# Router logits ahead of the third routed tile in TensorE's order

## Chip, cores, metric

One core of one Trainium2 chip. The metric is device time of one launch in microseconds. The kernel before takes 2915.3 us, the median of three runs (2914.86 to 2924.31).

## What is computed

The reference is a small model: image patches and text tokens are embedded (32 sequences of 165 tokens, 256 channels), followed by a time-mixing and channel-mixing layer, a layer of eight experts that each pick their tokens, and a second block. The change lies in the second block, which in short is

```python
normed = (x - mu) * rsqrt(var + 1e-5) * ln_g + ln_b
q, k, v, beta = split(normed @ w_qkvb + b_qkvb);  beta = sigmoid(beta);  k = k / norm(k)
# for each time step, 16 heads of 16 channels
S = S + outer(beta * (v - S k), k);   o = S q
x = x + o @ w_out + b_out
# each token takes its best expert of eight
probs  = softmax(xn @ router_w.T + router_b);  e = argmax(probs)
x = x + (xn @ expert_w[e].T + expert_b[e]) * probs[e]      # xn: x, normed again
```

## The kernel before

Three phases follow each other: tokens and the first layer, the experts, and `phase_delta`, the second block, to which everything here belongs. All engines' programs are written out by hand and meet through semaphores.

**Tiles.** The 165 time steps are cut into 14 chunks of 12 (the last has 9). A chunk is 12 steps x 32 sequences = 384 rows, three tiles of 128 rows. In the recurrence the partitions are 32 sequences x 4 groups of heads, and one step works on a state of 128 x 1024.

**Bodies.** `schedule` runs, on every engine, body 0 to body 15. Body c prepares chunk c+1 (norm and projections), runs the recurrence of chunk c (`delta`), does the attention output, second norm and router of chunk c-1 (`post`), and applies the experts to chunk c-2 (`routed`). Bodies 3 to 10 are four turns of a hardware loop with two bodies each; the others are written out. In bodies 2 to 12 all four stages are there. Body 13 has no preparation, body 14 no recurrence either, body 15 only `routed`.

**TensorE's order in a full body** (`body` in the tensor block, its end is in the listing): `weights` (turns the expert weights), routed tile 0, `post_a` (turns the attention rows, multiplies by `w_out`), `prep_chunk` (turns and projects the next chunk), reduction 0 of the retrieval products (`reduce_steps`, 32 instructions at L1608), routed tile 1, reduction 1, routed tile 2, `post_b` (turns the normed rows `dd`, multiplies by the router's matrix), reduction 2. A routed tile turns the rows weighed for each of eight experts in four pairs (L1541), which ScalarE copies to `xt` (L1707), and multiplies each pair by its experts' matrices, adding up in `py` (L1548). `post_b` interleaves: turn 0, turn 1, product 0, turn 2, product 1, product 2. Its products go to columns 256 to 279 of `py`, the bank in whose first half the routed tiles are added up; for this, routed tile 2 of body 14 waits for `s_ls` (logits less their maximum, the last read of these columns).

**ScalarE's order in a full body:** copy of the turned weights, weighing of tile 1 (eight instructions at L1699), routed tile 0, attention rows, norm and projections of the next chunk, routed tile 1 (with the output copy at L1710 and the output DMA at L1716), weighing of tile 2, `keys_and_betas` (L1662 to L1667), `norm_d` (the second norm, L1628), routed tile 2, evacuation of the three turned tiles (L1743), the router's exponentials (L1745), `keys_and_betas_end` (L1672 to L1676), weighing of the next tile 0, two output evacuations of the recurrence (L1756).

**VectorE's order:** the 12 recurrence steps (L1827 to L1836) with the statistics between them, then `router_a` (maximum L1877, subtraction L1878), `keys_end` (L1860, normed keys into PSUM, needed by the next step), `router_b` (L1882 to L1890, ending with the expert weights `wm`). In the bodies without a recurrence it also weighs the last chunk's rows (L1930).

`pt` are two PSUM banks for turned tiles; turned rows use the first 256 of their 512 columns. The free half of `pt[1]` takes reduction 2; the free half of `pt[0]` is unused.

Of the kernel before, what the change touches and what calls it, by code (L numbers as in the profile page):

```python
# [16 lines left out]
B, T, C = 32, 165, 256  # L17
# [14 lines left out]
E8 = 8  # L32
# [1078 lines left out]
NT3 = CH // TT  # L1111
# [32 lines left out]
def phase_delta(nc, A, s_turn, acc_rows, proj_rows, o_rows, out):  # L1144
# [5 lines left out]
    with ctx:  # L1150
# [6 lines left out]
        def pb(name, shape):  # L1157
            return ctx.enter_context(nc.psum_tensor("d_" + name, shape, fp32))
# [52 lines left out]
        pk = pb("pk", [128, 1024])  # L1211
        kn = pk[:, 0:CH * HD].rearrange("p (t n) -> p t n", n=HD)
        rk, ks = (pk[:, a:a + n] for a, n in ((CH * HD, HD), (CH * HD + HD, CH * HH)))
        py, po = pb("py", [128, 512]), pb("po", [128, 512])

        s_ld2, s_bld = sem("late_loads"), sem("bias_load")
# [201 lines left out]
        def _(pe):  # L1418
# [47 lines left out]
            def post_a(k):  # L1466
                pe.wait_ge(s_otl, k.of(16 * NT3, 16 * NT3))

                def turn_tile(i):
                    if i < 2:  # L1470
                        pe.wait_ge(s_oev, k.of(2, 2))

                        if k.it is None and k.off == 0:
                            pe.wait_ge(s_nte, 2 * NT3)
                        else:
                            pe.wait_ge(s_dte, k.of(NT3, 0))
                    else:
                        pe.wait_ge(s_ote, k.of(NT3, 1))
                    transposes(pt[i % 2], otm[:, i, :], s_ott)

                def multiply_tile(i):
                    pe.wait_ge(s_ote, k.of(NT3, i + 1))
                    wait(pe, s_woe, k.of(NT3, i))
                    if i == 0:
                        wait(pe, s_ls, k.of(1, 0))
                        wait(pe, s_oe, k.of(NT3, -NT3 + 1))
                    product(py[:, 0:C], ott[i], wout, B_OUT, C).then_inc(s_wo, 1)

                staggered(turn_tile, multiply_tile)

            def post_b(k, prep, ahead):
                def turn_tile(i):
                    if i < 2:
                        if prep:
                            pe.wait_ge(s_nte, k.of(NT3, 2 * NT3 + 2 + i))
                        else:
                            pe.wait_ge(s_ote, k.of(NT3, NT3))
                    else:
                        pe.wait_ge(s_dte, k.of(NT3, 1))
                    pe.wait_ge(s_ddn, k.of(NT3, i + 1))  # L1500
                    transposes(pt[i % 2], dd[k.par][:, i, :], s_dtt)

                def multiply_tile(i):
                    pe.wait_ge(s_dte, k.of(NT3, i + 1))
                    if i == 0:
                        pe.wait_ge(s_woe, k.of(NT3, NT3))
                        wait(pe, s_oe, k.of(NT3, -ahead))
                    return product(py[:, C + i * E8:C + (i + 1) * E8], dtile[i], wrt, B_RT, E8)

                turn_tile(0)  # L1510
                turn_tile(1)
                multiply_tile(0)
                turn_tile(2)
                multiply_tile(1)
                multiply_tile(2).then_inc(s_lg, 1)

            def prepared(k):

# [11 lines left out]
            def routed_tile(k, i, post, prep):  # L1530
# [24 lines left out]
                wait(pe, s_oe, k.of(NT3, i))  # L1555
                if i == 1 and post:
                    pe.wait_ge(s_woe, k.of(NT3, 2 * NT3))
                if i == 2 and post:
                    pe.wait_ge(s_ls, k.of(1, 2))
                V.matmul(py[:, 0:C], ident[:], h3[k.par][:, i, :], start=True, stop=False)  # L1560
                pe.wait_ge(s_fe, k.of(BANKS, 1))
                V.matmul(py[:, 0:C], wt[:, i, :], eb[:], start=False, stop=False)
# [7 lines left out]
            def body(c, prep, delta, post, routed, loads=True):  # L1570
# [13 lines left out]
                    routed_tile(c + (-2), 1, post, prep)  # L1584
                if prep:
                    reduce_steps(c, 1)
                if post and not delta:
                    post_b(c + (-1), prep, 1)
                if routed:
                    routed_tile(c + (-2), 2, post and not delta, prep)  # L1590
                if post and delta:
                    post_b(c + (-1), prep, 0)
                if delta and not prep:
                    reduce_steps(c, 1)
                if delta:
# [18 lines left out]
        def _(act):  # L1614
# [103 lines left out]
            def body(c, prep, delta, post, routed, loads=True):  # L1718
# [15 lines left out]
                    keys_and_betas(c + 1)  # L1734
                if post:
                    norm_d(c + (-1))
                if routed and not (post and not delta):
                    routed_tile(c + (-2), 2)
                if post:
                    k = c + (-1)  # L1740
                    for i in range(NT3):
                        act.wait_ge(s_dtt, k.of(NT3, i + 1))
                        V.activation(dtile[i][:].rearrange("p c n -> p (c n)"), pt[i % 2][:, 0:C], ACT.Copy).then_inc(s_dte, 1)  # L1743
                    act.wait_ge(s_ls, k.of(1, 1))
                    V.activation(ex[:], lgs[:], ACT.Exp).then_inc(s_ex, 1)  # L1745
                if routed and post and not delta:
                    routed_tile(c + (-2), 2)
                if prep:
                    keys_and_betas_end(c + 1)
                if post and delta:  # L1750
# [16 lines left out]
        def _(dve):  # L1767
# [104 lines left out]

            def router_a(k):
                l_rt.start(k)
                lg = py[:, C:C + NT3 * E8].rearrange("p (i e) -> p i e", e=E8)
                dve.wait_ge(s_lg, k.of(1, 1))
                l_rt.then(V.tensor_reduce(mx[:], lg, AX.X, ALU.max))  # L1877
                V.tensor_tensor(lgs[:], lg, over8(mx[:]), ALU.subtract).then_inc(s_ls, 1)  # L1878
# [128 lines left out]
```

## Time and profile before

| | |
|---|---|
| median of three runs | 2915.3 us |
| profiled execution | 2924.49 us, its span 2922.7 us |
| mean granted TensorE clock | 0.853 |
| TensorE products busy | 2339.0 us, 80% |
| VectorE busy | 1730.0 us, 59% |
| ScalarE busy | 1046.1 us, 36% |
| GpSimd busy | 820.3 us, 28% |

The span is that of one execution under the hardware profiler; busy shares are means over three phases of different kinds. A granted clock of 1 is 2.4 GHz, 0.5 is 1.2 GHz. The line L1548 (routed products) has 11% of the chain that ended last, more than any other line.

### The profile page before, as it was taken

How to read it: one execution, taken by the hardware profiler on the slowest of the kernel's cores; microseconds unless marked ns; L12 is line 12 of the kernel's file. 1: busy time of each engine (PE TensorE's matmuls, PEld its weight loads, DVE VectorE, ACT ScalarE, POOL GpSimd, SP SyncE). 2: the span in 40 equal slices, each digit the busy share in tenths (PEclk: the TensorE clock that was granted, in tenths of full speed). 3: DMA queues.
4: the chain of work that ended last, by engine and by line, in shares of the span. 5: the costliest groups of instructions: out<-in, count | busy, mean ns of one | idle time of the engine just before them, and what ended most of it. 6: DMA issues, size and time to landing. Idle time of an engine off the chain costs nothing. (4 is left out here: it accounts for less than half of the span.)

```text
span 2922.7 us, 28872 instructions
## 1 busy us (share of the span) xinstructions
PE 2339.0 (80%) x9134; PEld 1631.9 (56%) x9134; DVE 1730.0 (59%) x2270; ACT 1046.1 (36%) x1974; POOL 820.3 (28%) x709
## 2 busy tenths in 40 slices
PE   4888888888887417999982578889888898888988
PEld 3555555555554206666650346567665666656776
DVE  4666666566656375000002998877787777887731
ACT  2554445445544101222211123344333443344432
POOL 0121111111211005242421554443443434444320
PEclk6888888888988755999996778989888898899999
DMA  2000000000000100132313122112221122211200
GB/s 81 14 14 13 22 18 13 13 19 20 13 13 19 73 0 19 48 93 63 81 17 104 49 60 63 44 36 64 54 63 36 43 63 54 63 36 47 57 16 9
DMA packets 105329, 119.19 MB, mean 41 GB/s; under 512 B 35096, under 2 KB 95593, under 8 KB 102940
## 3 DMA queue, kind: packets, MB, share of 16 engines
q1 hardware_dynamic: 88264, 101.93, 12.3%
q0 software_dynamic: 11520, 10.85, 2.2%
q10 hardware_dynamic: 5460, 5.41, 0.6%
q8 instruction: 38, 0.62, 0.1%
q14 instruction: 47, 0.39, 0.0%
HBM read 68.60 MB, written 49.52 MB: 40 GB/s over the span
## 5 line engine op out<-in xcount | busy, mean ns | idle before, releaser
L1401 POOL TENSOR_TENSOR d_mqp<-d_state,d_qkvb 128x1024 f32<-128x1024 f32 x165 | 394.7, 2392 | 646.3 <-DVE d_state L1836 612.0
L289 POOL TENSOR_TENSOR tmp<-tmp 128x330 f32<-128x330 f32 x128 | 135.5, 1073 | 835.3 <-ACT tmp L538 835.3
L1548 PE MATMUL d_py<-d_wex,d_xt 128*128 128x256 f32 x1344 | 335.9, 401 | 35.8 <-ACT d_xt L1707 35.8
L1548 PEld LDWEIGHTS d_py<-d_wex,d_xt 128*128 128x128 f32 x1344 | 258.1, 200 | 84.8 <-ACT d_xt L1707 50.7
L1830 DVE TENSOR_REDUCE d_pk<-d_mk 128x64 f32<-128x1088 f32 x165 | 213.7, 1295 | 15.5 <-POOL d_mk L1384 1.4
L1836 DVE TENSOR_TENSOR d_state<-d_state,d_outer 128x1024 f32<-128x1024 f32 x165 | 202.1, 1225 | 11.7 <-POOL d_mqp L1401 5.9
L1827 DVE TENSOR_TENSOR d_mk<-d_state,d_pk 128x1024 f32<-128x1024 f32 x165 | 200.4, 1214 | 12.8 <-issue 8.7
L1833 DVE TENSOR_TENSOR d_outer<-d_u,d_pk 128x1024 f32<-128x1024 f32 x165 | 201.3, 1220 | 5.7
L1608 PE MATMUL d_po<-d_mqp,d_ident 128*128 128x256 f32 x896 | 199.7, 381 | 1.8 <-POOL d_mqp L1401 1.8
L1432 PE MATMUL d_pj<-d_wqkvb,d_nt 128*128 128x512 f32 x336 | 195.9, 711 | 0.0
L1608 PEld LDWEIGHTS d_po<-d_mqp,d_ident 128*128 128x128 f32 x896 | 171.2, 191 | 31.3 <-issue 6.0
L1707 ACT ACTIVATE d_xt<-d_pj 128x512 f32<-128x512 f32 x168 | 95.0, 590 | 251.8 <-PE d_pj L1541 251.7
L948 PE MATMUL e_pd<-e_w,e_hid 128*110 128x256 f32 x768 | 182.9, 393 | 0.0
L1095 DVE TENSOR_SCALAR e_oo<-e_pd,e_ckept 110x256 f32<-110x256 f32 x48 | 23.2, 483 | 266.9 <-PE e_pd L948 266.9
L373 PE MATMUL ps<-m,wck 128*128 128x330 f32 x512 | 164.8, 450 | 0.7 <-ACT tmp L538 0.7
L948 PEld LDWEIGHTS e_pd<-e_w,e_hid 128*110 128x110 f32 x768 | 133.6, 179 | 46.0 <-issue 16.6
L382 PE MATMUL ps<-tmp,wcv 128*128 128x330 f32 x512 | 155.1, 440 | 0.0
L935 PE MATMUL e_pu<-e_yt,e_w 128*128 128x330 f32 x512 | 145.6, 446 | 0.0
L838 POOL DMA_INDIRECT acc_rows<-e_oo,e_cidx x48 | 76.3, 1590 | 232.8 <-issue 201.0
L1608 PE MATMUL d_pt<-d_mqp,d_ident 128*128 128x256 f32 x448 | 122.6, 441 | 22.6 <-POOL d_mqp L1401 22.6
L1699 ACT ACTIVATE d_xw<-d_dd,d_wm 128x256 f32<-128x256 f32 x312 | 128.6, 494 | 32.8 <-DVE d_wm L1890 23.5
L373 PEld LDWEIGHTS ps<-m,wck 128*128 128x128 f32 x512 | 100.6, 198 | 51.2 <-issue 7.2
(267 smaller groups left out, 3969.9 us busy)
## 6 DMA issues: line engine op xcount, KB each, us to landing
proj_rows<-d_pr SPq DMA_DIRECT2D x42, 512.0 KB, 2.6
d_qkvb<-proj_rows SPq DMA_DIRECT2D x56, 384.0 KB, 6.6
e_w<-in_w SPq DMA_DIRECT2D x8, 1028.0 KB
e_w<-in_w SPq DMA_DIRECT2D x8, 1024.0 KB
d_h<-acc_rows SPq DMA_DIRECT2D x42, 128.0 KB
o_rows<-d_o SPq DMA_DIRECT2D x56, 96.0 KB, 2.1
d_otm<-o_rows SPq DMA_DIRECT2D x42, 128.0 KB, 2.2
out_dram<-d_outb ACTq DMA_DIRECT2D x41, 128.0 KB
```

The costliest lines, as they stand in the source:

```text
L373: last = V.matmul(ps[s][:, 2 + f % 2, 0:NP], wck[:, c, f * 128:(f + 1) * 128], compc(tl[s]["m0"], c), start=c == 0, stop=c == CT - 1)
L382: last = V.matmul(ps[s][:, m, 0:NP], wcv[:, f, m * 128:(m + 1) * 128], hidden(s, f), start=f == 0, stop=f == FT - 1)
L935: last = V.matmul(pu[:, k % 3, 0:NP], w1[s][:, c * F1 + f * 128:c * F1 + (f + 1) * 128], yt[s][:, c, g * NP:(g + 1) * NP], start=c == 0, s ...
L948: last = V.matmul(pd[0:ROWT, j, 0:C], hid[g][:, f, j * ROWT:(j + 1) * ROWT], w2[s][:, f, :], start=False, stop=f == FT - 1)
L1401: V.tensor_tensor(out, heads(S[:]), along_i(D[c.par][:, t, 0:HD]), ALU.mult).then_inc(s_mq, 1)
L1432: last = V.matmul(out, x[:, c, :], w[:, c, :], start=False, stop=c == CT - 1)
L1548: last = V.matmul(py[:, 0:C], xt[q % 2][:, n // CT, c, :], wex[:, c, e * C:(e + 1) * C], start=False, stop=q == 3 and n == 2 * CT - 1)
L1608: last = V.matmul(out, ident[:], x[:, :, j, :], start=j == 0, stop=j == DH - 1)
L1827: l_step.mark(V.tensor_tensor(mk[t % 2][:, :, 0:DH].rearrange("p (h i) j -> p h i j", h=HH), heads(S[:]), along_i(k), ALU.mult))
L1830: V.tensor_reduce(rk, mk[t % 2][:], AX.X, ALU.add).then_inc(s_rk, 1)
L1833: l_step.then(V.tensor_tensor(heads(ou[:]), u[:].rearrange("p (h i) -> p h i", h=HH).unsqueeze(3).broadcast_to([128, HH, DH, DH]), along_i ...
L1836: V.tensor_tensor(S[:], S[:], ou[:], ALU.subtract).then_inc(s_st, 1)
```

## The change

In TensorE's order `post_b` now stands ahead of routed tile 2 in every body that has both. Inside `post_b` all three turns come first, then one wait for the third evacuation, then the three products. The logits go to columns 256 to 279 of `pt[0]` (`lgp`) instead of `py`. The wait for `s_ls` of the chunk before moves, in `post_a`, from the first product to the first turn; routed tile 2 no longer waits for `s_ls`. In ScalarE's order the three evacuations now precede routed tile 2, and the exponentials stand behind it in every body, also in body 14, where they stood ahead of it. VectorE reads the logits from their new place, and its order stays.

```diff
+        lgp = pt[0][:, C:C + NT3 * E8]
@@ post_a
                 def turn_tile(i):
+                    if i == 0:
+                        wait(pe, s_ls, k.of(1, 0))
...
                     if i == 0:
-                        wait(pe, s_ls, k.of(1, 0))
                         wait(pe, s_oe, k.of(NT3, -NT3 + 1))
@@ post_b
-                def multiply_tile(i):
-                    pe.wait_ge(s_dte, k.of(NT3, i + 1))
-                    if i == 0:
-                        pe.wait_ge(s_woe, k.of(NT3, NT3))
-                        wait(pe, s_oe, k.of(NT3, -ahead))
-                    return product(py[:, C + i * E8:C + (i + 1) * E8], dtile[i], wrt, B_RT, E8)
-
-                turn_tile(0)
-                turn_tile(1)
-                multiply_tile(0)
-                turn_tile(2)
-                multiply_tile(1)
-                multiply_tile(2).then_inc(s_lg, 1)
+                for i in range(NT3):
+                    turn_tile(i)
+                pe.wait_ge(s_dte, k.of(NT3, NT3))
+                for i in range(NT3):
+                    last = product(lgp[:, i * E8:(i + 1) * E8], dtile[i], wrt, B_RT, E8)
+                last.then_inc(s_lg, 1)
@@ routed_tile
-                if i == 2 and post:
-                    pe.wait_ge(s_ls, k.of(1, 2))
@@ TensorE's body
-                if post and not delta:
-                    post_b(c + (-1), prep, 1)
+                if post:
+                    post_b(c + (-1), prep)
                 if routed:
-                    routed_tile(c + (-2), 2, post and not delta, prep)
-                if post and delta:
-                    post_b(c + (-1), prep, 0)
+                    routed_tile(c + (-2), 2, False, prep)
@@ ScalarE's body
-                if routed and not (post and not delta):
-                    routed_tile(c + (-2), 2)
                 if post:
...
                         V.activation(dtile[i][:].rearrange("p c n -> p (c n)"), pt[i % 2][:, 0:C], ACT.Copy).then_inc(s_dte, 1)
+                if routed:
+                    routed_tile(c + (-2), 2)
+                if post:
                     act.wait_ge(s_ls, k.of(1, 1))
                     V.activation(ex[:], lgs[:], ACT.Exp).then_inc(s_ex, 1)
-                if routed and post and not delta:
-                    routed_tile(c + (-2), 2)
@@ router_a
-                lg = py[:, C:C + NT3 * E8].rearrange("p (i e) -> p i e", e=E8)
+                lg = lgp.rearrange("p (i e) -> p i e", e=E8)
```

## Rows read from the trace of the kernel before

**Rows 1.** VectorE's waits, 1560 to 2922 us: total us, times, longest

```profile
DVE d_mx L1877 <- PE d_py L1432: 116.3, 13, 16.9
```

**Rows 2.** Chain that ended last, 2263 to 2310 us: start, us, what

```profile
2286.33 0.49 ACT d_xt L1707
...
2294.95 0.39 ACT d_outb L1710
...
2296.10 0.39 ACT d_dt L1743
...
2298.94 8.58 PE d_pt L1608 x32
```

**Rows 3.** ScalarE's timeline, 2276 to 2312: start, us, instruction, idle before

```profile
2284.76 1.57 ACT L1628 ACTIVATE d_dd<-d_h,d_shift,d_rs 128x256 f32<-128x256 f32 x3
...
2297.57 0.38 ACT L1743 ACTIVATE d_dt<-d_pt 128x256 f32<-128x256 f32 x1 [0.81 <-PE d_pt L1425]
2299.47 0.22 ACT L1745 ACTIVATE d_ex<-d_lgs 128x24 f32<-128x24 f32 x1 [1.52 <-DVE d_lgs L1878]
...
2302.59 3.31 ACT L1699 ACTIVATE d_xw<-d_dd,d_wm 128x256 f32<-128x256 f32 x8 [1.75 <-DVE d_wm L1890]
2305.81 0.57 ACT L1756 ACTIVATE d_o<-d_po 128x512 f32<-128x512 f32 x1
2307.55 0.38 ACT L1756 ACTIVATE d_o<-d_pt 128x256 f32<-128x256 f32 x1 [1.17 <-PE d_pt L1608]
2307.88 0.48 ACT L1693 ACTIVATE d_wt<-d_pj 8x384 f32<-8x384 f32 x1
2308.27 3.29 ACT L1699 ACTIVATE d_xw<-d_dd,d_wm 128x256 f32<-128x256 f32 x8
```

**Rows 4.** TensorE's timeline: start and end of routed tile 1, start of tile 2

```profile
2266.97 1.04 PE L1541 MATMUL d_pj<-d_ident,d_xw 128*128 128x128 f32 x8
...
2276.88 0.38 PE L1608 MATMUL d_po<-d_mqp,d_ident 128*128 128x256 f32 x1
...
2283.79 1.04 PE L1541 MATMUL d_pj<-d_ident,d_xw 128*128 128x128 f32 x8
```

**Rows 5.** TensorE's timeline, 2294 to 2299.5: turn, products, third reduction

```profile
2297.11 0.42 PE L1425 MATMUL d_pt<-d_ident,d_dd 128*128 128x128 f32 x2
2297.46 0.17 PE L1430 MATMUL d_py<-d_brow,d_ones 3*128 3x8 bf16 x1
...
2298.11 0.17 PE L1430 MATMUL d_py<-d_brow,d_ones 3*128 3x8 bf16 x1
...
2298.79 1.20 PE L1608 MATMUL d_pt<-d_mqp,d_ident 128*128 128x256 f32 x2
```

**Rows 6.** Stretches, TensorE: from:to, length, busy (instructions), granted clock, DMA share, GB/s

```profile
2283.60:2286.80 3.20, 2.28 (x14) 1.00 0.00 0
...
2298.80:2302.10 3.30, 3.30 (x9) 0.52 0.00 0
2800.40:2807.00 6.60, 6.60 (x18) 0.50 0.00 0
```

**Rows 7.** TensorE's timeline, end of body 12: third reduction

```profile
2750.50 7.15 PE L1608 MATMUL d_pt<-d_mqp,d_ident 128*128 128x256 f32 x32
```

**Rows 8.** TensorE's timeline, body 13: routed tile 2, turns of `dd`, next reduction

```profile
2799.93 1.63 PE L1541 MATMUL d_pj<-d_ident,d_xw 128*128 128x128 f32 x8 [4.40 <-ACT d_xw L1699]
...
2813.18 0.60 PE L1425 MATMUL d_pt<-d_ident,d_dd 128*128 128x128 f32 x4
...
2816.97 8.84 PE L1608 MATMUL d_po<-d_mqp,d_ident 128*128 128x256 f32 x32
```

**Rows 9.** Body 14's chain (tile 2, expert weights); before them VectorE's router in body 13

```profile
2817.90 0.18 DVE L1882 TENSOR_REDUCE d_sm<-d_ex 128x3 f32<-128x24 f32 x1 [0.29 <-ACT d_ex L1745]
...
2819.40 0.18 DVE L1890 TENSOR_TENSOR d_wm<-d_mask,d_rc 128x24 f32<-128x24 f32 x1 [0.25 <-DVE d_mask L1888]
...
2873.45 1.80 PE d_pj L1541 x8
...
2887.82 0.19 DVE d_wm L1890
```

**Rows 10.** Stretches, TensorE: one loop body, and body 11

```profile
2190.00:2282.00 92.00, 81.66 (x334) 0.89 0.20 52
2558.00:2647.00 89.00, 79.09 (x334) 0.92 0.20 54
```

More of the change, by code:

```diff
@@ L1489, in post_a, with post_b @@
                 staggered(turn_tile, multiply_tile)
-            def post_b(k, prep, ahead):
+            def post_b(k, prep):
                 def turn_tile(i):
```

## Prediction

> **What bounds the kernel now.** I read four views in this order: the page's busy shares, the waits of VectorE over the last phase, the chain of work between 2263 and 2310 us, and the timelines of single engines there. The change touches only the last phase, a loop over 14 chunks of 12 time steps. I call the loop's passes bodies 0 to 15. In bodies 2 to 12 all stages overlap, and these eleven are alike.
>
> VectorE's wait list seems to justify the change: it waits 116.3 us in 13 places for the router's logits [rows 1]. The chain says that this wait is not what has to shrink. Near the end of a body it runs over TensorE's routed products, over ScalarE (weighing, norm, evacuation), then over the third routed tile from 2286.33 to 2294.95, the turn and product of the logits, and then TensorE's third reduction of 8.58 us until the next body starts [rows 2]. VectorE's recurrence is in that stretch only through the few router operations between the logits and the exponentials. So TensorE and ScalarE, handing each other work, set the period of 92.1 us; VectorE idles because it is ahead. A change of order is worth what it does to the start of the next body on those two.
>
> **The change, part by part, in a body of the loop.** At present TensorE turns the first two pairs of routed tile 2 while ScalarE is still busy with keys and norm. The evacuation of the first pair starts as soon as the norm is done, 2284.76 + 1.57 = 2286.33 [rows 2, 3]. So tile 2's first turns cost no time now. Afterwards the turns of the normed rows and the logits must come first, and they need the norm: that cover is gone.
>
> New order, step by step:
> - Norm rows done at 2286.33. The first two turns hide beside the norm's second and third row.
> - ScalarE evacuates the first turned tile, 0.38 [rows 3]; TensorE's third turn waits for that bank half: it starts at about 2286.8. From a turn's start to its evacuation is 2297.11 to 2297.57, 0.46 [rows 3, 5]. The third tile is evacuated from 2287.2 to 2287.6.
> - The change also puts all three products behind the third evacuation. One takes 2298.11 - 2297.46 = 0.65 [rows 5], three take 1.95: done at about 2289.6.
> - Routed tile 2 then runs whole, like tile 1, from 2266.97 to 2276.88, 9.91 us [rows 4]. TensorE is through at 2299.5; now it is through with everything ahead of the third reduction at 2298.79 [rows 5]: +0.7.
> - ScalarE's output copy starts 0.2 after tile 2's end, at 2299.7; copy and DMA issue take 1.15, as from 2294.95 to the next evacuation at 2296.10 [rows 2]. The exponentials start at about 2300.9, against 2299.47 now [rows 3]: **+1.4**. What is saved here, the dt evacuation and the maximum behind tile 2, is contained in this.
>
> What moves at no cost: the maximum and the subtraction on VectorE happen some ten us earlier, inside its idle time [rows 1], but the next VectorE step still needs ScalarE's inverse norm, which stays behind the exponentials. No DMA changes its number. The output DMA of tile 2 is issued from ScalarE a few us later, and nothing in the chain waits for it. The next body's first turn now waits for the subtraction of logits; its routed tile 0 waits already for expert weights computed after it, so this wait has long been met. GpSimd and SP keep their order.
>
> Hand-over to the next body: now the first weighing (2302.59 + 3.31 = 2305.90) has 1.65 to spare before ScalarE's evacuation that waits for the third reduction at 2307.55 [rows 3]. Afterwards it ends at 2307.3, then two output evacuations (one 0.38, the longer about 0.57) and the weight evacuation (0.39 until the next instruction) follow: the next weighing starts at 2308.6 instead of 2308.27 [rows 3]. **+0.3 per body**; on TensorE the +0.7 is more than repaid by the clock, as follows.
>
> **The clock.** In the present stretch before tile 2 TensorE is granted 1.00 (2.4 GHz), and after the logits, a stretch of short turns and 8-column products with a gap, it gets 0.52 (close to 1.2 GHz) from 2298.8 on [rows 6]. That makes the third reduction 8.58 [rows 2] instead of 7.15 in body 12 [rows 7], about 1.5 us. The change puts the same light work, with 1.5 us idle ahead of it (the second reduction ends just before 2283.79, the first normed row a third into the norm, at about 2285.3 [rows 3, 4]), before routed tile 2. I expect the low clock there instead. Its cost L is not in the trace for this place. It can't be a gain, since the clock is already full there. Low bound 0; the reduction pays 1.5; body 13, where tile 2 follows 4.40 us of idle time, runs 2799.93 to 2813.18, 13.25 instead of 9.91, so 3.3 [rows 8], at 0.50 [rows 6]; body 14, where tile 2 follows idle time and then the logits, takes 2873.45 to 2887.8, 14.35, so 4.4 [rows 9]. I take L = 2.0: a bit above the 1.5, as 1.5 us of idle is nearer to that case than to the 4.40. The third reduction gets its 1.5 back and ends before ScalarE has finished the first weighing, so ScalarE's path decides when the next body starts, and the gain doesn't reach it. **Per body 0.3 + 2.0 = 2.3; eleven bodies: 25.3.**
>
> The Trainium skill ("TensorE: Matmul & The Clock Gate", Part 4: PE-mode transpose) says that transposes don't count as activity for the clock. By it the turns between the routed products would hold the clock down longer than I take here; the trace's body 14 could be read so, tile 1 in the loop, all at 1.00, not.
>
> **Ends of the phase.** Body 1 has no routed tile, and VectorE is busy up to the logits: nothing. Body 13 (no preparation): logits after the norm, about 2799.8 + 4.9 plus 1 for the low clock = 2805.7, then tile 2 with 13.25 to 2819.0 against 2816.97 for the next reduction now; that reduction, 8.84 now, regains up to 1.7, so +1 taken (0.3 to 2). Body 14: TensorE already did the logits first, so its order gains nothing; its products now all wait for the third turn, +0.5. But the exponentials, which overlapped tile 2, now come behind it: after tile 2 (2887.8) come copy and DMA issue 1.0, exponentials to sum 0.25, then 2819.40 - 2817.90 = 1.5 to the expert weights, which now start at 2887.82 [rows 9]. +2.7, with the order **+3.2**, in full on the end.
>
> **Sum:** 25.3 + 1 + 3.2 = 29.5 us. Profiled execution: 2924.5 + 29.5 = 2954. It is 9.2 above the median of the runs shown, so on the median: 2915.3 + 29.5 = **2945**. With L from 1 to 3.3 this case gives 11 x 1.3 + 4 = 18 to 11 x 3.6 + 5 = 45: 2933 to 2960.
>
> **The rivals.**
> *A, the clock pays back (not slower).* Place: the stage of the attention output and the next projections, at light load and low clock in the loop. Bodies of 92 us run at 0.89 mean, body 11 takes 89 at 0.92 [rows 10]. Starting this stage at another moment could give nine loop bodies the short form: -3 each, so 29.5 - 27 = +2.5: 2918, within 0.3%. For: nothing in the work differs between these bodies but the loop's own bookkeeping. Against: it needs luck in every body. 0.17.
> *B, the logits' stretch is clock-neutral and A's payback comes too (faster).* With L = 0 a body costs 0.3; with -3 in nine bodies: 11 x 0.3 + 4 - 27 = -20: 2895. It decides for faster once a body gains over 1.2 us (8.7 + 4 us over eleven bodies). For: the reduction's 1.5 are regained. Against: rows 8 and 9, each a low clock on tile 2 after a gap. 0.10.
> *C, the clock stays high, no payback.* 11 x 0.3 + 4 = +7: 2922, within 0.3%. 0.08.
> *D, the low clock lasts through tile 2, as in body 14.* Mechanism: turns and 8-column products are too light to end it. L = 4.4: 11 x 4.7 + 5 = +57: 2972. The skill's rule above ("TensorE: Matmul & The Clock Gate", Part 4: PE-mode transpose) points this way; body 14 agrees, body 13 not. 0.07.
>
> **How the numbers follow.** Forecast case 0.58, A 0.17, B 0.10, C 0.08, D 0.07. A measurement of this kernel can tell about 0.3%, 8.7 us. Faster: B, 0.10. Same: A and C, 0.25, of which a little goes to either side: 0.24. Slower: 0.66. The range from 2915 (A with its margin) to 2962 (the forecast case's end) holds the forecast case, A and C, 0.83.
>
> **What would show it.** In the changed trace: VectorE's wait for the logits gone and an almost equal or longer one (8 to 11 us) before the normed keys, released by ScalarE's inverse norm; TensorE idle 1.5 to 2 us between the second reduction and the turn of the normed rows; routed tile 2 taking over 10.5 us with a granted clock under 1; the third reduction back at 7.1; the period of a loop body 94 to 95.5. In the tail, the expert weights no longer wait for tile 2's end alone but come 3 us after it. The prediction is wrong if the period stays at 92 or falls, above all if tile 2 runs at 1.00 or the projection stage keeps its clock.

## The result and the profile after

| | before | after |
|---|---|---|
| median | 2919.8 us (4 runs, 2914.9 to 2931.3) | 2960.3 us (4 runs, 2954.3 to 2968.4) |
| profiled execution, span | 2924.5, 2922.7 us | 2968.4, 2966.7 us |

The ratio is 1.0135, with a 95% interval from 1.0112 to 1.0158: slower, beyond the 0.3% that can be told. The forecast of 2945 had the sign right, and 2960.3 lies just inside the upper end of its range, 2962. Its +29.5 us is 1.0101 of the 2924.5 it was made against, just under the interval: the loss was sized too small.

Page of the kernel after, the span and the busy times:

```profile
span 2966.7 us, 28857 instructions
PE 2366.4 (80%) x9134; PEld 1654.2 (56%) x9134; DVE 1732.9 (58%) x2270; ACT 1045.1 (35%) x1974; POOL 819.0 (28%) x709
```

VectorE, ScalarE and GpSimd work as long as before. TensorE's products take 27 us more, with no instruction added that would explain it.

VectorE's waits after, 1560 to 2970 us (total us, times, longest):

```profile
DVE d_pk L1850 <- ACT d_inv L1665: 144.5, 12, 14.6
...
DVE d_sm L1872 <- ACT d_ex L1737: 29.1, 2, 14.6
DVE d_mx L1867 <- PE d_pt L1433: 22.7, 2, 18.5
```

The wait for the logits fell from 116.3 us [rows 1] to 22.7, as the change intends. In its place stand 144.5 us ahead of the normed keys: ScalarE's inverse norm now stands behind routed tile 2. The VectorE waits were moved, not removed.

TensorE's timeline after (start, us, instruction, idle before it and its releaser): a loop body from the second reduction to the third (2212 to 2239), the next one (2308), body 13 (2833) and body 15 (2927):

```profile
2212.86 0.90 PE L1426 MATMUL d_pt<-d_ident,d_dd 128*128 128x128 f32 x4 [1.53 <-ACT d_dd L1619]
2214.02 0.44 PE L1426 MATMUL d_pt<-d_ident,d_dd 128*128 128x128 f32 x2 [0.26 <-ACT d_dt L1732]
2214.94 0.17 PE L1431 MATMUL d_pt<-d_brow,d_ones 3*128 3x8 bf16 x1 [0.47 <-ACT d_dt L1732]
...
2217.64 1.95 PE L1536 MATMUL d_pj<-d_ident,d_xw 128*128 128x128 f32 x8
...
2231.48 7.07 PE L1599 MATMUL d_pt<-d_mqp,d_ident 128*128 128x256 f32 x32
...
2308.24 1.95 PE L1536 MATMUL d_pj<-d_ident,d_xw 128*128 128x128 f32 x8
...
2319.53 1.68 PE L1599 MATMUL d_pt<-d_mqp,d_ident 128*128 128x256 f32 x7
...
2833.76 1.85 PE L1426 MATMUL d_pt<-d_ident,d_dd 128*128 128x128 f32 x6 [4.98 <-ACT d_dd L1619]
...
2852.88 7.07 PE L1599 MATMUL d_po<-d_mqp,d_ident 128*128 128x256 f32 x32
...
2927.53 0.49 PE L1522 MATMUL d_pj<-d_ident,d_wm 128*8 128x128 f32 x3 [2.86 <-issue]
2929.72 1.97 PE L1536 MATMUL d_pj<-d_ident,d_xw 128*128 128x128 f32 x8 [1.70 <-DVE d_xw L1920]
...
2944.21 1.04 PE L1536 MATMUL d_pj<-d_ident,d_xw 128*128 128x128 f32 x8
```

Before the turns of the normed rows TensorE is idle for 1.53 us, then for 0.26 and 0.47 us on evacuations. Routed tile 2 follows and takes 2231.48 - 2217.64 = 13.84 us, where tile 1 took 9.91 [rows 4]. In the next body, one of the short ones below, it takes 11.29 (2308.24 to 2319.53). Over bodies 2 to 12 tile 2 takes 13.4 to 14.3 us in eight and 11.3 in three. The third reduction is back at 7.07, against 8.58 [rows 2]. TensorE's stretches after (from:to, length, busy and instructions, granted clock, DMA share, GB/s): the loop as a whole, the same body, and body 15:

```profile
1840.00:2740.00 900.00, 790.05 (x3195) 0.90 0.19 51
...
2207.90:2212.80 4.90, 3.43 (x16) 1.00 0.00 1
2212.80:2217.60 4.80, 3.92 (x21) 0.78 0.00 0
2217.70:2224.90 7.20, 7.20 (x21) 0.50 0.00 0
2225.00:2231.40 6.40, 6.40 (x33) 0.94 0.00 0
...
2929.70:2939.00 9.30, 9.29 (x27) 0.50 0.01 2
```

The clock is 1.00 before the gap, falls during the turns and the logits' products, is 0.50 (1.2 GHz) for the first half of tile 2, and nearly full again (0.94, of 2.4 GHz) from 2225 on. Before, the low stretch lay on the reduction [rows 6].

This gives the account of a long loop body, counted along TensorE. From the end of the second reduction to the start of the third TensorE takes 2231.48 - (2212.86 - 1.53) = 20.15 us, before 2298.79 - 2283.79 = 15.00 [rows 4, 5]. The third reduction is 1.6 shorter (7.07; 8.68 in the body before the one of the rows). What is left of the body is 68.4 us in both kernels, by the starts of the third reduction in the two traces (2135.86 and 2231.48 after, 2206.72 and 2298.79 before). So the body grows by 5.15 - 1.6 = 3.55 us.

ScalarE's timeline after shows the hand-over to the next body:

```profile
2231.68 0.38 ACT L1701 ACTIVATE d_outb<-d_py 128x256 f32<-128x256 f32 x1 [2.86 <-PE d_py L1543]
...
2232.83 0.22 ACT L1737 ACTIVATE d_ex<-d_lgs 128x24 f32<-128x24 f32 x1 [0.77 <-ACT d_outb L1701]
...
2235.86 3.30 ACT L1690 ACTIVATE d_xw<-d_dd,d_wm 128x256 f32<-128x256 f32 x8 [1.67 <-DVE d_wm L1880]
...
2240.18 3.29 ACT L1690 ACTIVATE d_xw<-d_dd,d_wm 128x256 f32<-128x256 f32 x8
```

The exponentials wait for tile 2's copy and DMA issue, and ScalarE goes from the first weighing to the next with no wait for the reduction. The reduction's last output is copied from 2239.55 on, a good 1 us after its end (2231.48 + 7.07 = 2238.55). So the larger part of the regained 1.5 us goes unused on this path, as foreseen, though not all of it.

**Where the 44 us are.** The start of the expert weights `wm` marks each body. Time from one to the next, worked out from the two profiled executions (columns: bodies 1 to 2, 2 to 3, up to 13 to 14):

```
before 93.8 90.3 92.0 92.0 91.8 92.2 91.9 92.2 92.0 89.2 86.3 65.4 68.4
after  99.9 96.3 95.3 95.8 95.5 88.1 96.2 88.1 93.2 87.4 95.8 71.3 71.4
```

2.5 us are there when body 1's weights start; in the other runs this start lies anywhere between 1740 and 1758 us. Body 2 loses 6.1, bodies 3 to 12 lose 22.0 together, body 13 loses 5.9, body 14 loses 3.0. Another 4.6 come in body 15. The eleven full bodies are not alike: body 12 alone loses 9.5 (86.3 to 95.8), and its time at low clock rises from 3.4 to 27.3 us. Bodies 7, 9 and 11 (88.1, 88.1, 87.4) have no low clock ahead of tile 1; body 6 has 13.7 us of it there.

### The profile page after: what moved, and what is told of

Its sections match the earlier page's. It is cut to its first block and busy times, and to the rows that moved or that the text cites. A ratio compares the mean times of both kernels' runs of the same rounds, so it can differ in the third digit from the quotient of the medians.

```text
span 2966.7 us, 28857 instructions
## 1 busy us (share of the span) xinstructions
PE 2366.4 (80%) x9134; PEld 1654.2 (56%) x9134; DVE 1732.9 (58%) x2270; ACT 1045.1 (35%) x1974; POOL 819.0 (28%) x709
## 5 line engine op out<-in xcount | busy, mean ns | idle before, releaser
L1543 PE MATMUL d_py<-d_wex,d_xt 128*128 128x256 f32 x1344 | 352.2, 415 | 25.4 <-ACT d_xt L1698 25.4
L1543 PEld LDWEIGHTS d_py<-d_wex,d_xt 128*128 128x128 f32 x1344 | 270.4, 209 | 80.1 <-ACT d_xt L1698 35.3
L1433 PE MATMUL d_pj<-d_wqkvb,d_nt 128*128 128x512 f32 x336 | 188.6, 688 | 0.0
L877 ACT ACTIVATE e_hid<-e_pu,e_w 128x330 f32<-128x330 f32 x128 | 68.6, 536 | 160.9 <-PE e_pu L935 160.9
```

Source lines behind the costliest of these rows:

```text
L1433: last = V.matmul(out, x[:, c, :], w[:, c, :], start=False, stop=c == CT - 1)
L1543: last = V.matmul(py[:, 0:C], xt[q % 2][:, n // CT, c, :], wex[:, c, e * C:(e + 1) * C], start=False, stop=q == 3 and n == 2 * CT - 1)
```

## The experiments

All ratios are against the kernel before, timed on the same chip in the same turns, each with its 95% interval. A reading of a loop body is of one body unless it says otherwise. Filling products write into PSUM columns that nobody reads at that time; they leave all results as they are.

**VectorE's wait: `dve_load`** adds four state-sized operations to bodies 1 to 12 of the kernel before, ahead of `router_a`.

```diff
+                if post and prep:
+                    for n in range(4):
+                        V.tensor_tensor(extra[:], S[:], ou[:], ALU.subtract).then_inc(s_extra, 1)
```

> The kernel before, with four more subtractions of 128x1024 (about 1.22 us each, 5 us) on VectorE between the last recurrence step and the router, in bodies 1 to 12. The result of these is used nowhere. My theory (TensorE and ScalarE set the period, VectorE is ahead by the 7.9 us that it waits for the logits): bodies 2 to 12 keep their 92 and 89 us, the wait for the logits falls to about 3 us, and at most body 1 pays its 5: +0 to +6 us. Rival (VectorE's wait is what bounds a body, so logits earlier should have helped): +5 us in each of 12 bodies, +60 us, ratio 1.02.

Measured: 1.001 [0.9987, 1.0033], median 2922.8. VectorE's wait for the logits:

```profile
DVE d_mx L1878 <- PE d_py L1433: 37.3, 13, 16.9
```

79 of the 116.3 us [rows 1] were used up by extra work and no change of time can be told. That wait was slack and could give nothing back.

**Grouped logits, old place: `place_only`** keeps the new columns and the three grouped products, but puts `post_b` behind tile 2 again on TensorE in the bodies with a recurrence; ScalarE's order is that of before.

```diff
-                if post:
+                if post and not delta:
                     post_b(c + (-1), prep)
...
+                if post and delta:
+                    post_b(c + (-1), prep)
```

> The changed kernel with the order of before on TensorE and ScalarE (routed tile 2, then turns and logits), so that only the place of the logits, the waits that follow from it and the products behind all three turns are left of the change. My theory (the order costs, not the place): the turn of the third tile is no longer covered by the first product, about 0.5 us per body in 12 bodies, +6 us, ratio 1.002 (1.000 to 1.004). Rival (the shared bank or the grouping of the products is what costs): most of the changed kernel's +39.5 us, ratio over 1.008.

Measured: 1.0038 [1.0019, 1.0057], median 2930.2, inside the expected range. About 11 us are lost without the change of order; grouping, new place and moved wait are not told apart. In the profiled executions these 11 us don't lie in bodies 4 to 10, which keep their 92.0 to 92.4 us, but mainly in bodies 3, 12 and 13. TensorE now waits twice for evacuations, ahead of the third turn and ahead of the products, and the third reduction behind them stays slow (all 32 instructions take 9.72 us, at full clock 7.07):

```profile
2301.45 0.44 PE L1426 MATMUL d_pt<-d_ident,d_dd 128*128 128x128 f32 x2 [1.19 <-ACT d_dt L1736]
2302.37 0.17 PE L1431 MATMUL d_pt<-d_brow,d_ones 3*128 3x8 bf16 x1 [0.48 <-ACT d_dt L1736]
```

**The tail: `tail_exp`** moves only body 14's exponentials back ahead of its tile 2.

```diff
-                if routed:
+                if routed and not (post and not delta):
                     routed_tile(c + (-2), 2)
...
+                if routed and post and not delta:
+                    routed_tile(c + (-2), 2)
```

> The changed kernel, but in body 14 the exponentials stand ahead of routed tile 2 on ScalarE, as before the change. My theory: the expert weights of the last chunk again wait only for tile 2's end, 3 us earlier, and TensorE, which idled for those 3 us, should keep its clock in body 15, whose first tile took 14.5 instead of 9.9 us: 7 us less than the changed kernel, ratio to before about 1.011. Rival a (only the wait is worth something): 3 us less, 1.0125. Rival b (the tail is hidden): 1.0135.

Measured: 1.0100 [1.0073, 1.0126], median 2950.4; 0.35% under the kernel after, but the two intervals overlap. What settles it is the traces: up to body 13 every body is within 0.1 us as long as in the kernel after, and from there to the end the kernel is 7 us shorter, as expected. The first routed tile of body 15 on TensorE:

```profile
2915.72 1.09 PE L1536 MATMUL d_pj<-d_ident,d_xw 128*128 128x128 f32 x8 [1.69 <-DVE d_xw L1922]
...
2925.69 0.49 PE L1536 MATMUL d_pj<-d_ident,d_xw 128*128 128x128 f32 x3
```

The tile takes 9.97 us. In the kernel after (last rows of its timeline above) the late exponentials open an idle time of 2.86 us (0.39 here); the same tile then runs at 0.50 and takes 14.5 us (2929.72 to 2944.21). The tail's exponentials so cost twice: 2.5 us by which the weights come later (71.4 against 68.9 from body 13's to body 14's), and 4.5 us of clock.

**The clock on tile 2, taken out: `fill`** keeps TensorE busy through the gaps in bodies 2 to 13: 12 instructions ahead of the turns, 2 and 4 behind the second and third.

```diff
+            def fill(k, n):
+                for _ in range(n):
+                    V.matmul(py[:, C:2 * C], ident[:], h3[k.par][:, 0, :], start=True, stop=True)
...
+                if filled:
+                    pe.wait_ge(s_oe, (k + (-1)).of(NT3, 2))
+                    fill(k + (-1), 6)
...
                     turn_tile(i)
+                    if filled and i:
+                        fill(k + (-1), i)
```

> The changed kernel with nine full products (128x256, about 0.25 us each) put into TensorE's idle time: six ahead of the turn of the normed rows, one and two between the turns and the logits, in bodies 2 to 13; they write to columns that nothing reads. The order of all else stays. Theory that the low clock on tile 2 (cost L of 3.9 us in most bodies) is what costs, and that idle time brings it: TensorE is busy throughout, tile 2 runs at 1.00 or nearly, 2 to 4 us less per body, ratio to before 0.998 to 1.006. Rival (the lost cover costs, and the turns and 8-column products alone bring the low clock, or it does not matter): no gain, or 1 us more per body for the products that are not hidden, ratio 1.013 to 1.018.

Measured: 0.999 [0.9969, 1.0011], median 2917.2, as expected. With tile 2 at full clock the changed kernel is level with the kernel before. TensorE:

```profile
2285.17 2.75 PE L1495 MATMUL d_py<-d_h,d_ident 128*128 128x256 f32 x12
...
2291.72 1.07 PE L1545 MATMUL d_pj<-d_ident,d_xw 128*128 128x128 f32 x8
...
2301.67 1.67 PE L1608 MATMUL d_pt<-d_mqp,d_ident 128*128 128x256 f32 x7
```

Tile 2 takes 9.95 us, as tile 1 does, and so in all of bodies 2 to 13. This is the strongest single run of the study: 18 added instructions in a body make the kernel after faster by 1.4%, with the order left as the change made it. It doesn't show that the order is free. From the end of the second reduction to the third TensorE takes 2301.67 - 2285.17 = 16.50 us, 1.5 more than before (15.00), and this is made up by the third reduction, which no longer runs at low clock. The like comparison is with the kernel before, filled (`before_fill` below).

**What kind of filling: `fill_turns`** is `fill` with turns (transposes) in place of products, the same number of instructions.

```diff
-                    V.matmul(py[:, C:2 * C], ident[:], h3[k.par][:, 0, :], start=True, stop=True)
+                    for a in range(0, C, 128):
+                        V.transpose(py[:, C + a:C + a + 128], h3[k.par][:, 0, a:a + 128], ident[:])
```

> As the filled kernel (dense products in TensorE's idle time ahead of and between the turns), but each product of 128x256 is replaced by two turns of 128x128, so that TensorE is as busy at the same places, with turns only. Theory 1 (idle time brings the low clock): the clock on tile 2 stays at 1.00 as in the filled kernel, ratio to before 0.996 to 1.003. Theory 2 (turns and 8-column products are too light, busy or not; the Trainium skill's page TensorE: Matmul & The Clock Gate, Part 4, says that turns don't count): tile 2 runs at half clock for its first 4 to 8 us as in the changed kernel, ratio 1.012 to 1.020. After the cover run I hold theory 2.

Measured: 0.9959 [0.9935, 0.9984], median 2906.9: theory 2, which I held, is wrong.

```profile
2268.00 1.47 PE L1496 MATMUL d_py<-d_ident,d_h 128*128 128x128 f32 x12
...
2273.65 1.07 PE L1546 MATMUL d_pj<-d_ident,d_xw 128*128 128x128 f32 x8
...
2283.60 0.59 PE L1609 MATMUL d_pt<-d_mqp,d_ident 128*128 128x256 f32 x2
```

On tile 2 turns hold the clock as well as products (9.95 in all of bodies 2 to 13), and are half as long. Over the 900 us from 1840 to 2740 the kernel spends 133 us at low clock, `fill` 102. The rule of the Trainium skill ("TensorE: Matmul & The Clock Gate", Part 4: PE-mode transpose), that transposes don't count as activity for the clock, doesn't hold for these f32 turns.

**Which gap: `fill_first`** fills only the first gap (12 instructions), not the two short ones.

```diff
                     turn_tile(i)
-                    if filled and i:
-                        fill(k + (-1), i)
```

> As the filled kernel, but only the six dense products ahead of the turns, none between turns and logits. Theory a (the whole light stretch of 4 us counts): the clock on tile 2 falls again in part of the bodies, ratio to before 1.003 to 1.010. Theory b (only the 1.5 us of idle time count): as the filled kernel, 0.997 to 1.001. Theory c (nothing but dense work directly ahead helps): 1.012 to 1.016.

Measured: 1.0080 [1.0053, 1.0107], median 2942.3: the ratio of theory a.

```profile
2290.97 0.17 PE L1431 MATMUL d_pt<-d_brow,d_ones 3*128 3x8 bf16 x1 [0.47 <-ACT d_dt L1739]
...
2292.84 1.07 PE L1543 MATMUL d_pj<-d_ident,d_xw 128*128 128x128 f32 x8
...
2302.79 0.38 PE L1606 MATMUL d_pt<-d_mqp,d_ident 128*128 128x256 f32 x1
```

Here tile 2 is at 9.95 too, with the two short gaps (0.26, 0.47) left: in bodies 3 to 12 filling the 1.53 us gap is enough for tile 2. In bodies 2 and 13 it is not (13.2 and 14.1 us). Body 13 points to the short gaps. There the filling ends early in both kernels and the same 1.66 us of idle time are left ahead of the turns; by their edits the two differ in the short gaps alone. It is one body of each, not a measured effect. First `fill` and its tile 2, then `fill_first` and its tile 2 (columns of the stretches as above):

```profile
2800.31 0.90 PE L1426 MATMUL d_pt<-d_ident,d_dd 128*128 128x128 f32 x4 [1.66 <-ACT d_dd L1628]
...
2806.10:2816.00 9.90, 9.90 (x54) 1.00 0.00 0
```

```profile
2813.56 0.90 PE L1426 MATMUL d_pt<-d_ident,d_dd 128*128 128x128 f32 x4 [1.66 <-ACT d_dd L1626]
...
2818.10:2832.20 14.10, 14.10 (x53) 0.69 0.00 1
```

Half of the loss stays. By the clock's records in the traces 167 us of the 900 us from 1840 to 2740 are at low clock, against 184 after, 177 before and 102 in `fill` (184 of 900 at half speed is the mean of 0.90 above). Bodies 4 to 10 are as long as before, 92.1 to 92.4; the loss against the kernel before lies mainly in bodies 11 to 14, 14 us in the profiled executions. Why the short gaps matter for stages elsewhere in the body was not found.

**Another cover: `cover`** puts only the first two turned pairs of tile 2 ahead of `post_b` on TensorE, where before they hid behind ScalarE's norm.

```diff
+                if routed and post:
+                    routed_tile(c + (-2), 2, False, prep, 0)
                 if post:
                     post_b(c + (-1), prep)
```

> The changed kernel, but the first two pairs of routed tile 2 are turned ahead of the normed rows, in the time in which TensorE idled, as their cover was before the change. Nothing is added. Theory of the low clock through idle time: the turns both save their own 0.9 us behind the logits and fill most of the 1.5 us of idle time, so the clock on tile 2 falls less: 1 to 3 us less per body than the changed kernel, ratio to before 1.001 to 1.010. Rival (only dense products hold the clock, turns don't, as the Trainium skill's page TensorE: Matmul & The Clock Gate, Part 4, has it): the low clock on tile 2 stays, only the 0.9 us per body come back, ratio 1.010 to 1.011.

Measured: 1.0146 [1.0119, 1.0173], median 2963.4: no better than the change, and worse than both theories said.

```profile
2383.73 1.04 PE L1536 MATMUL d_pj<-d_ident,d_xw 128*128 128x128 f32 x8
2385.43 0.91 PE L1426 MATMUL d_pt<-d_ident,d_dd 128*128 128x128 f32 x4 [0.66 <-ACT d_dd L1624]
...
2390.20 1.20 PE L1556 MATMUL d_py<-d_h,d_ident 128*128 128x256 f32 x2
...
2403.23 1.03 PE L1604 MATMUL d_pt<-d_mqp,d_ident 128*128 128x256 f32 x4
```

The gap shrinks to 0.66 us, and the rest of tile 2 still takes 13.03 us, where `fill` takes 9.04 for it (9.95 less the first turns' 0.91). So giving the cover back gains nothing while the low clock stays (what it is worth at full clock this run can't tell), and a shorter gap with short turns and small products behind it still loses the clock.

**The exponentials: `exp_in_tile`** puts ScalarE's exponentials and the end of the keys between the second and third pair of tile 2.

```diff
+                    if mid and q == 1:
+                        mid()
```

> The changed kernel, but on ScalarE the exponentials, the inverse norm and the exponential of beta stand between the second and the third evacuation of routed tile 2, where ScalarE idles 5.8 us, instead of behind the tile; the logits are known by then. My theory (ScalarE's part behind the tile, 3 us from the exponentials to the first weighing, decides the next body's start, with TensorE's reduction 1 us behind it): 1 us less per body in eleven bodies, and 7 us less in the tail: ratio to before 1.006 to 1.009. Rival (the period hangs on TensorE and its clock alone): only the tail's 7 us, ratio 1.011.

Measured: 1.016 [1.0131, 1.0188], median 2967.9; even the rival, 1.011, was too low. ScalarE:

```profile
2417.06 3.30 ACT L1690 ACTIVATE d_xw<-d_dd,d_wm 128x256 f32<-128x256 f32 x8 [0.77 <-ACT d_outb L1703]
...
2422.81 0.39 ACT L1752 ACTIVATE d_o<-d_pt 128x256 f32<-128x256 f32 x1 [1.97 <-PE d_pt L1599]
...
2423.60 0.89 ACT L1690 ACTIVATE d_xw<-d_dd,d_wm 128x256 f32<-128x256 f32 x2
```

The weighing follows tile 2 at once, but ScalarE then waits 1.97 us for the third reduction. From tile 2's start (2401.84) to the next weighing it is 21.8 us instead of 22.5 (2217.64 to 2240.18): 0.8 gained in the body read. The measurement doesn't show it. In the same trace 249 us of the 900 are at low clock, against 184; that the one undid the other is likely but was not tested.

**The work woven in: `woven`** lets TensorE do the three turns and the logits between tile 2's own pairs: real work as the filling.

```diff
+                if b:
+                    b[0](0)
+                    b[0](1)
                 multiply_pair(0)
                 turn_pair(2)
+                if b:
+                    b[0](2)
                 multiply_pair(1)
                 turn_pair(3)
+                if b:
+                    b[1]()
                 multiply_pair(2)
```

> The changed kernel, with the turns of the normed rows and the logits woven into routed tile 2 on TensorE (first two turns ahead of its first products, the third behind its third turn, the logits behind its fourth), ScalarE's evacuations likewise. Tile 2's first turns have their cover back, no idle time and no stretch of light work stands ahead of it, and the roundtrip behind it is gone too. Theory: third reduction 1 us earlier than in the kernel before and at full clock, exponentials 0.3 us earlier, next body 1.4 us earlier: 11 bodies -15 us, tail +5: ratio to before 0.994 to 0.999. Rival (the light work costs the clock wherever it stands): about as before, ratio 1.000 to 1.005.

Measured: 0.9911 [0.9883, 0.9938], median 2894.9: faster than both kernels, and by more than expected.

```profile
2359.38 1.04 PE L1537 MATMUL d_pj<-d_ident,d_xw 128*128 128x128 f32 x8
...
2361.40 0.66 PE L1426 MATMUL d_pt<-d_ident,d_dd 128*128 128x128 f32 x4
...
2372.61 7.07 PE L1611 MATMUL d_pt<-d_mqp,d_ident 128*128 128x256 f32 x32
```

Tile 2 with the logits inside takes 13.23 us at full clock (before, tile 2 and the logits behind it: 15.00). After, tile 2 alone took more.

**`woven_exp`** adds the exponentials of `exp_in_tile`, behind the fourth pair's copy.

```diff
+                        if q == 3:
+                            mid()
```

> As the woven one, and with the exponentials, the inverse norm and the exponential of beta ahead of tile 2's output copy, where ScalarE waits 2.9 us for the last products. Theory: the first weighing starts right behind the output copy, so that TensorE alone decides: 2.7 us less per body than the kernel before, and nothing in the tail: -30 us, ratio 0.988 to 0.993. Rival (ScalarE's part there is hidden): as the woven one but for the tail, 5 to 7 us less than that.

Measured: 0.9832 [0.9792, 0.9872], median 2874.1. The same hand-over that gave nothing in `exp_in_tile` gives 0.8% here. Where it does so the trace doesn't show: the six runs spread from 2849 to 2888, the profiled one (2885.6) is among the slowest, and its bodies 4 to 10 are 88.5 to 88.7 us long, as in `woven`. The weighing on ScalarE starts right behind the output copy and its DMA issue:

```profile
2368.64 3.30 ACT L1702 ACTIVATE d_xw<-d_dd,d_wm 128x256 f32<-128x256 f32 x8 [0.77 <-ACT d_outb L1718]
```

**The kernel before, filled: `before_fill`** adds eight instructions between the second turn and the first logits' product of the kernel before, in bodies 2 to 13.

```diff
+                if not ahead and not (k.it is None and k.off == 0):
+                    for _ in range(4):
+                        V.matmul(pj[:, 0:C], ident[:], h3[(k + (-1)).par][:, 0, :], start=True, stop=True)
```

> The kernel before, with four dense products of 128x256 in the 1.2 us in which TensorE waits ahead of the first logits, in bodies 2 to 13. If light work ahead of the third reduction is what makes that reduction 8.6 instead of 7.1 us, the reduction comes back to 7.1 and, as TensorE's end of the reduction now decides the next body's start, a body loses up to 1.5 us: ratio 0.990 to 0.997. Rival (ScalarE's path decides the next body's start already now, or the low clock only moves to the next light stretch): 0.998 to 1.002.

Measured: 0.9898 [0.9869, 0.9926], median 2886.8.

```profile
2282.54 1.89 PE L1514 MATMUL d_pj<-d_h,d_ident 128*128 128x256 f32 x8
...
2286.50 7.15 PE L1611 MATMUL d_pt<-d_mqp,d_ident 128*128 128x256 f32 x32
```

The third reduction takes 7.15 instead of 8.58 [rows 2] and the body 88.7 instead of 92.1. The kernel before had lost clock in the same place, only less. The reduction gives back less than half of these 3.4 us. The rest comes from stages behind it: ahead of tile 1 a loop body has 10.2 us at low clock here, 17.1 before.

This run is the fair measure of the changed order. It and `fill` both keep the clock behind their gaps and spend the same time at low clock from 1840 to 2740 us (103 and 102 us), yet stand at 0.9898 and 0.999, with intervals apart; `fill_turns` stands at 0.9959. With the clock held in both, the changed order so stays 0.6 to 0.9% slower. How much of that is the longer filling was not separated.

**Everything filled: `woven_exp_dense`** adds to `woven_exp` fillings ahead of the attention output, ahead of the projections and in routed tile 0.

```diff
+                        if filled:
+                            dense(py[:, C:2 * C], k + (-1), 4)
...
+                if i == 0 and post and prep:
+                    pe.wait_ge(s_ls, k.of(1, 1))
+                    dense(pt[0][:, 0:C], k, 7)
...
+                if routed and post and prep:
+                    dense(pj[:, 0:C], c + (-2), 5)
```

> The woven kernel with early exponentials, and dense products whose result nothing reads in three other waits of TensorE, in bodies 2 to 12: seven ahead of routed tile 0's first products (2.0 us of idle time), four ahead of the first attention output product (1.4 us), five ahead of the turns for the projections (1.7 us). Theory (the low clock follows idle time, also where the loop has its longest low stretch, 13.7 us from the attention output to the projections): most of that stretch rises to 1.00 and the period falls from 88.7 us by 3 to 7 us: 30 to 70 us less, ratio to the kernel before 0.955 to 0.975. Rival (light load as such keeps the clock down there, idle time filled or not): no gain and up to 1 us more per body, ratio 0.983 to 0.988.

Measured: 0.9799 [0.9766, 0.9832], median 2863.2, the lowest of all, but the interval overlaps that of `woven_exp`: its own share isn't settled. TensorE from 1840 to 2740 us (columns as above), first in the kernel before, then in `woven_exp_dense`:

```profile
1840.00:2740.00 900.00, 798.55 (x3281) 0.90 0.20 52
```

```profile
1840.00:2740.00 900.00, 842.22 (x3826) 0.99 0.21 54
```

With the clock at 0.99 eight of bodies 2 to 12 take 84.1 to 84.5 us and three 87.4 to 90.3. Expected was more (0.955 to 0.975). What holds the bodies at 84.5 was not tested; the fillings' own time is in it too.

## Why the prediction came out as it did

- **What bounds.** Right. TensorE and ScalarE set the period, VectorE's 116.3 us were slack: `dve_load` used 79 of them unpunished.
- **Lost cover, logits at about 2 us, ScalarE's hand-over, +0.3 a body.** The path went as foreseen. From the second reduction's end to the next weighing it is now 2240.18 - 2211.33 = 28.85 us, before 2308.27 - 2283.79 = 24.48 [rows 3, 4]: +4.4, close to the 0.3 and the L of 3.9 measured in this body. The logits' products took 2217.64 - 2214.94 = 2.7 us instead of 1.95, since the clock falls among them already. On TensorE the order alone was sized at +0.7; `fill`, its fillings included, has +1.5, and against `before_fill` the order is not free.
- **L, the low clock on tile 2, taken as 2.0.** The step that was mis-sized. Mechanism and place were right (0.50 from 2217.7 on, reduction back at 7.07, and `fill` gives the loss back). But L is 13.84 - 9.91 = 3.9 in the body read and 1.4 in the next. Over bodies 2 to 12 it is 3.5 to 4.4 in eight and 1.4 in three, 3.3 on the mean, the upper end of what the forecast allowed. The argument that 1.53 us of idle is nearer to the reduction's 1.5 us than to body 13's 3.3 failed: the size doesn't grow with the gap in that way.
- **Rival A was not wrong either.** It expected single bodies to win back clock in the projection stage. Three of the eleven (88.1, 88.1, 87.4) are 1.8 to 4.1 us shorter than the same body before, with no low clock ahead of tile 1. The mean clock of the loop is 0.90 in both kernels. The reverse happened too: body 12, short before, lost 9.5. With the measured L the forecast's sum would have been 11 x (0.3 + 3.3) = 39.6; bodies 2 to 12 lost 28.1 against 25.3 forecast. This near agreement is luck in good part: a larger loss a body, set against a part of A.
- **Body 13: +1 taken, 5.9 measured.** From tile 1's end to the next reduction it is now 24.1 us (2833.76 - 4.98 to 2852.88) against 21.4 [rows 8]: +2.7, near the +2 that the forecast's times give (2819.0 against 2816.97). The first error was to set the reduction's regained 1.7 against it: the reduction did fall from 8.84 to 7.07, but the expert weights start 0.5 us later still behind its start, so nothing came back. The second was to put nothing ahead of tile 1's end, where 2.7 us were lost; there TensorE has 10.2 us at low clock, before 3.4.
- **Body 14: +3.2 forecast, 3.0 measured.** Right; `tail_exp` gives 2.5 of them to the exponentials.
- **Body 15: nothing forecast, 4.6 measured.** Missed: I costed what the late exponentials delay, not the clock that the idle time of 2.86 us takes from the tile behind it. `tail_exp` shows this tile at 9.97 us once the gap is gone.
- **Rivals B, C and D.** B and C needed L = 0, which no body showed. D had the size of L nearly right, but not its mechanism: turns don't end the clock (`fill_turns`), and the clock is back in the second half of tile 2.
- **The order itself.** With tile 2's clock held (`fill`, `fill_turns`) the changed kernel is level with the kernel before or a little faster, but 0.6 to 0.9% slower than the kernel before with its own clock held (`before_fill`, 0.9898). `woven`, which has the logits inside tile 2 and adds nothing, is level with that (0.9911).

## What to carry to other kernels

Before moving work on TensorE, ask what it leaves idle or light ahead of a long stretch of products, and price the low clock on that stretch, once for each place where a new gap opens. A gap of 1.5 us with short turns and small products behind it cost 3.5 to 4.4 us in most bodies here; filling it and the two short ones behind it, with products that nobody reads or better with work that has to be done anyway, turned a loss of 1.35% into none and the kernel before into one 1.0% faster. To price a change of order, hold the clock in both kernels: against the unfilled kernel before, the order looks free. A gain on another engine (`exp_in_tile`) may only appear once the clock is held (`woven_exp`); that is worth a second try, though here only the totals show it.

## What was not expected of the hardware

- Time spent at low clock isn't additive by place. Filling only the large gap brought tile 2 to full clock in ten of twelve bodies and yet gave back 0.55% of 1.35%; in `cover` and `exp_in_tile` the loop spent 232 and 249 of 900 us at low clock, more than the 184 of after, with no new large gap.
- Idle time alone doesn't settle the clock. In body 13 of `fill_turns` 2.98 us of idle time stand ahead of the turns, and tile 2 behind them still takes 9.95 us; in a loop body of after 1.53, 0.26 and 0.47 us are enough to lose it.
- Body lengths of quite different kernels repeat the same few values: 84.5, 88.7, 92.1 and 95.5 us. In most bodies of the loop `woven`, `woven_exp` and `before_fill` share 88.7, before and `fill_first` 92.0 to 92.4, `cover` and `exp_in_tile` 95.5; `fill` has 92.0 to 92.1 in bodies 4, 5, 6 and 10 and 86.3 to 90.7 in the others from 4 on. Savings of a few tenths of a microsecond in a body often didn't show: in `exp_in_tile` 0.8 us less between two steps left the body at 95.5. What sets these values was not tested.
